# All 32 attention steps of a pre-norm block written out on every engine, in place of three, a loop of three, and five

## What was changed

`batches` calls each engine's `step` 32 times with a plain number. Before, the steps 0 to 2 and 27 to 31 were called so, and the steps 3 to 26 were eight turns of a loop whose body is three steps. `step`, and all that it calls, is unchanged; so is the loop of the expert part.

```diff
         def batches(eng, step):
 
 
-            for u in range(NBUF):
-                step(u, 0, u, 3)
-            with eng.Fori(1, B // NBUF - 1) as r:
-                for u in range(NBUF):
-                    step(r * NBUF + u, r, u, 3)
-            for i in range(B - 2 - NBUF, B):
+            for i in range(B):
                 step(i, i // NBUF, i % NBUF, min(3, B - 1 - i))
```

## The computation

```python
# attention, on layernorm(x)
q_blhd = jnp.einsum('bld,dhk->blhk', x_bld, Wq)
latent_bll = jnp.einsum('bld,dc->blc', x_bld, Wkv_down)
k_blhd = jnp.einsum('blc,chk->blhk', latent_bll, Wk_up)
v_blhd = jnp.einsum('blc,chk->blhk', latent_bll, Wv_up)
attn = jnp.einsum('bqhd,bkhd->bhqk', q_blhd, k_blhd) / jnp.sqrt(HD)
attn = jax.nn.softmax(jnp.where(mask, attn, neg_inf), axis=-1)   # causal
y_blhd = jnp.einsum('bhqk,bkhd->bqhd', attn, v_blhd)
return jnp.einsum('bqhd,hdo->bqo', y_blhd, Wout)
...
# experts, on layernorm(x) with x = x + attention
logits = xf @ gate_w.T + gate_b
logits = logits * jax.lax.rsqrt(ms + eps) * rms_w
gates = jax.nn.softmax(logits / TEMPERATURE, axis=-1)
g, idx = jax.lax.top_k(gates, TOP_K)
norm_g = masked / (masked + 1e-06)
h = jax.nn.gelu(jnp.einsum('nd,edh->neh', xf, w1) + b1, approximate=False)
y = jnp.einsum('neh,ehd->ned', h, w2) + b2
out = (y * norm_g[:, None, None]).sum(axis=1)
```

## Baseline

| | |
|---|---|
| time, median of 3 | 1049.78 us (1049.01 to 1050.37) |
| the profiled execution's own time | 1048.26 us |
| its span in the profile | 1046.5 us |
| instructions | 25388 |
| TensorE busy | 971.3 us (93%) |
| VectorE busy | 809.5 us (77%) |
| ScalarE busy | 642.1 us (61%) |
| GpSimd busy | 521.3 us (50%) |
| mean granted TensorE clock | 0.948 |
| attention steps / expert part | up to about 660 us / from there on |

### Profiler output for the unedited kernel

The page is one execution under the profiler, slowest core; times in us unless marked ns, Lnnn a source line. Parts: engine busy times, 40 slices in busy tenths (PEclk is TensorE's granted clock), DMA queues, the critical chain, the costliest instruction groups (busy, mean ns, idle before and its releaser), DMA issues. The chain is left out here.

```text
span 1046.5 us, 25388 instructions
## 1 busy us (share of the span) xinstructions
PE 971.3 (93%) x7822; PEld 790.6 (76%) x7822; DVE 809.5 (77%) x3274; ACT 642.1 (61%) x989; POOL 521.3 (50%) x483
## 2 busy tenths in 40 slices
PE   5499999989898989989899987899999999999997
PEld 5377777877777878778777764688888888888885
DVE  4699997978787878879688985577777777777775
ACT  3045553645445545446355553688888888888886
POOL 2148674765565746647557666333433333333440
PEclk9589998989898998989899988999999999999999
DMA  9534554444353543535445430000000000000000
GB/s 278 136 84 119 129 130 98 118 117 113 94 132 102 130 110 94 136 95 123 106 106 133 114 83 23 21 11 11 11 10 10 10 20 10 10 10 10 10 11 21
DMA packets 55188, 80.87 MB, mean 77 GB/s; under 512 B 9828, under 2 KB 40580, under 8 KB 55108
## 3 DMA queue, kind: packets, MB, share of 16 engines
q1 hardware_dynamic: 51892, 78.96, 29.9%
q10 hardware_dynamic: 3216, 1.07, 0.4%
HBM read 7.64 MB, written 4.19 MB: 11 GB/s over the span
## 5 line engine op out<-in xcount | busy, mean ns | idle before, releaser
L571 DVE CUSTOM_DVE_ANT_0 scores_q<-scores_q,mask 128x128 f32<-128x128 f32 x1008 | 323.5, 390 | 7.4 <-PE scores_q L874 5.0
L663 DVE TENSOR_TENSOR Qstack<-probs,Qstack 128x512 fp32r<-128x512 f32 x256 | 176.8, 691 | 91.0 <-ACT probs L509 89.6
L450 ACT ACTIVATE probs<-scores_k 128x1536 f32<-128x1536 f32 x126 | 182.9, 1452 | 69.8 <-PE scores_k L889 69.0
L969 PE MATMUL bank<-Qstack 128*128 128x512 f32 x768 | 218.2, 392 | 4.9 <-DVE Qstack L663 4.8
L327 POOL TENSOR_SCALAR_AFFINE_SELECT probs<-probs 128x512 f32<-128x512 f32 x256 | 160.5, 650 | 66.8 <-ACT probs L450 66.7
L969 PEld LDWEIGHTS bank<-Qstack 128*128 128x128 f32 x768 | 143.3, 188 | 39.3 <-issue 7.4
L507 ACT ACTIVATE Qstack<-scores_q,b_col 128x512 fp32r<-128x512 f32 x192 | 132.3, 689 | 44.6 <-PE scores_q L962 29.5
L440 ACT ACTIVATE O<-bank 128x256 f32<-128x256 f32 x128 | 46.2, 382 | 155.0 <-PE bank L903 129.8
L571 DVE DVE_READ_ACCUMULATOR2_ANT qmax<- 128x1 f32 x1024 | 140.6, 137 | 0.7
L509 ACT ACTIVATE probs<-scores_q,b_col 128x512 f32<-128x512 f32 x192 | 130.7, 681 | 0.0
L962 PE MATMUL scores_q<-q_hi,Qstack 128*128 128x512 f32 x384 | 123.4, 403 | 0.0
(11 more groups left out here) (157 smaller groups left out, 1724.9 us busy)
## 6 DMA issues: line engine op xcount, KB each, us to landing
Qstack<-q_hi SPq DMA_DIRECT2D x256, 128.0 KB, 2.3
Qstack<-q_lo SPq DMA_DIRECT2D x128, 128.0 KB, 2.3
rdb<-rden SPq DMA_DIRECT2D x128, 128.0 KB, 2.1
out<-probs SPq DMA_DIRECT2D x16, 256.0 KB, 2.3
w_raw<-in_L_ffn_w SPq DMA_DIRECT2D x1, 1024.0 KB, 11.2
X<-in_L_attn_x_bld SPq DMA_DIRECT2D x1, 768.0 KB, 6.4
probs<-in_L_attn_Wq SPq DMA_DIRECT2D x1, 512.0 KB, 4.1
probs<-in_L_attn_Wout SPq DMA_DIRECT2D x1, 512.0 KB, 7.7
```

The source lines that it names most:

```text
L450: act.activation(Pr[(NG * u + t) % PR][:, 0:PG], bank[:, :, :].rearrange("p a q -> p (a q)"), ACT.Exp).then_inc(exp_done, 1)
L571: ins = dve.tensor_tensor_reduce(part, part, late, 1.0, MASKED, ALU.add, ALU.max, qmax[:, G * t + j, min(a_, 1):min(a_, 1) + 1])
L663: dve.tensor_tensor(h_lo[k % NH], hid[k % NH], h_hi[k % NH].bitcast(F32), ALU.subtract).then_inc(hlo_done, 1)
L969: ins = pe.matmul(sum_banks[u][:, :], ws[:, k, :], hs[k % NH], start=(k == 0 and m == 0), stop=(k == HC - 1 and m == 2))
```

## Forecast, written ahead of the run

The prediction took TensorE to bound the kernel, with VectorE not far behind. Removing seven turns of 5.5 us (17 us idle, some 21 us clock) gave 1049.8 - 38 = 1012 us, range 1007 to 1025.

## On the chip

Faster: a run takes 3.7% less time than it did.

The kernel with all steps written out takes 1010.74 us (median of 4, 1009.43 to 1010.81), where the kernel before takes 1049.39 us beside it. The ratio is 0.963, with a 95% interval of 0.9613 to 0.9647: 38.7 us less.

A forecast was written before the change was run, and what follows sets the result against it.

The forecast's parts named there:

- An undisturbed step takes 17.2 us, and straight code keeps that up.: Attention steps: one takes 17.2 us undisturbed; instructions in a straight line keep engines fed, so 21 steps would take 361 us.
- The other outcome that the prediction named: The 24 written-out steps each stall 5.5 us as a turn does, adding 94 us, giving 1143 us; chance of slower 0.04.
- The two divides that give the 17.2 us belong to straight code.: Divides at 133.10 and 150.30 us, early in attention: taken as already straight code, giving the undisturbed step of 17.2 us.
- Seven turns cost 5.5 us each, 38 us.: Attention loop, 21 steps: 399.6 us against 361 us; the excess is 17 us TensorE idle and some 21 us lower clock.
- Both the idle time and the clock loss hang on the turn.: Behind each loop turn: TensorE's extra idle of 2.5 us and its clock loss of 3 us both depend on the turn.
- The change removes every turn on every engine.: Attention loop: all its turns go on every engine; the feed-forward part keeps its own loop and its time.
- The steps become the same instructions with constants in place of register values.: The loop's 24 attention steps: same instructions, constants for register values, nothing added to a step.
- Some us may be left, of a clock loss or a late instruction.: After the change: part of the clock loss returning from another stall, or late instructions here and there, some us in all.

## Afterwards

### Why the prediction was right

The main cause of the gain: VectorE no longer turns back in its program. Behind each of seven turns its first operation, the reciprocal of the sums, started 2.0 to 2.6 us later than in other steps; TensorE, which bounds these steps, stood idle for it 2.2 to 2.8 us and then ran for a while at the lower clock. With VectorE alone written out, and the other four engines still in their loops, the kernel took 1009.73 us, as fast as with all written out (1010.74 us); with VectorE alone in the loop it took 1048.55 us, against 1049.39 us before.

- **An undisturbed step takes 17.2 us, and straight code keeps that up.** It held. The 21 steps between the divides at 149.89 and 511.88 us took 361.99 us, 17.24 us each. Most are 17.11 to 17.17 us apart, and now and then one takes 17.4 to 17.7 us, 1.6 us too much in all. The other outcome that the prediction named, straight code that is not delivered fast enough over a long stretch, did not come about anywhere.
- **The two divides that give the 17.2 us belong to straight code.** This reading was wrong, and it did no harm. The kernel divides the output of a sequence one step later, so the divides at 133.10 and 150.30 us stand in the steps 4 and 5, in the first pass through the loop's body. What shows straight code at full pace in the kernel before are the divides at 549.87, 566.99, 584.14 and 601.28 us, the last three of them in written-out steps, 17.12 to 17.15 us apart.
- **Seven turns cost 5.5 us each, 38 us.** The 21 steps gave back 37.6 us, and the whole span 38.8 us. Within the 38 us the prediction took TensorE's idle time from one turn and put it at 17 us; the seven waits are 18.5 us in all, less the usual 0.3 us each 16.4 us, so that some 21 us are left for the clock, as it said.
- **Both the idle time and the clock loss hang on the turn.** The prediction had this from their order in time. That idle time alone brings the clock down was shown by a stall put into the written-out kernel: an added reciprocal on VectorE in seven steps, with no loop in the attention steps, left TensorE idle 2.0 us each time, and the clock fell to half behind it. That run took 1036.17 us, 25.4 us more than without the stalls; 14.3 us are idle time, and the other 11 us are put down to the clock. The Trainium skill, "TensorE: Matmul & The Clock Gate", section "HAM oscillation — how this bites in real kernels", tells of the same course for waits on a DMA of about 3 to 5 us: each wait lets the clock fall, and the next work starts at 1.2 GHz. The trace agrees on the course, with a wait on VectorE in place of a DMA, and with a shorter one: 0.54 granted in the 7 us from 0.6 us behind an idle time of 2.03 us, that is 1.2 GHz for nearly all of them, and 1.00 (2.4 GHz) over the 60 us ahead.
- **The change removes every turn on every engine.** True, but only VectorE's counted. The prediction read the late start on VectorE, but did not say whether the turns of the others cost too, and its sum did not need it. A turn of TensorE, ScalarE, GpSimd or SyncE costs nothing that the runs can measure: the kernel with only VectorE written out still has all of them.
- **The steps become the same instructions with constants in place of register values.** They do, and this is not where the time went. With VectorE's loop body doubled to six steps, three turns and as many register steps as before, the kernel took 1024.53 us: 4.6 to 4.9 us for each turn left, a little less than the 5.5 us, and nothing for the steps.
- **Some us may be left, of a clock loss or a late instruction.** Nothing to speak of was: over the steps of the loop the granted clock stays at 1.00. The time is 1.3 us below the 1012 us, no more than the four executions differ among themselves (1009.43 to 1010.81 us).

What a turn waits for is told by the DMA queues that carry instructions, 8 and 14. With the other engines alike, queue 14 brings 57 packets with seven turns of VectorE, 45 with three and 36 with none: three packets of about 8 KB (0.47 MB in 57) for each turn. In the kernel before one of them starts at each turn just as VectorE's last operation ends and a second one 1.0 to 1.4 us later, and VectorE's next operation starts 2.2 to 2.4 us after that. The Trainium skill, "Runtime: NRT & Kernel Launch", section "Instruction fetch mechanics", says that a taken branch to a place outside the part of the program that the engine holds makes it fetch that part by DMA before it goes on. By that rule, the trace agrees: packets are fetched anew at each turn, and VectorE shows 3.0 to 3.8 us of idle time that no other engine's work ended. That the fetch, and not the branch itself, fills these microseconds is inferred from this and was not tried separately.

The same turn is free on the other four engines, and it brings no packets there. With VectorE alone written out, and the other four still turning, queue 14 brings a packet every 22 to 27 us in the loop's steps with none grouped at the turns, and queue 8 brings none between 161 and 531 us. This fits with the fetch as the cause, too. Why these engines need no fetch is not shown; that queue 8 serves TensorE's program, the longest, is a guess. For GpSimd and ScalarE a late start could also hide: between 120 and 560 us of the kernel before GpSimd waits 126.5 us in 23 waits for one copy of ScalarE, and ScalarE 50.2 us in 23 waits for TensorE's transposes.

### What to carry to other kernels

Look at the first instruction of a loop's body on every engine: idle time put down to "issue" that comes back once per turn is the price of the turn, and it matters on the engine that the bounding one waits for at that place. Written-out steps that already run beside the loop give the time that all steps would take. Where the size of the program matters, writing out the one engine that stalls gives the whole gain, and a longer loop body gives a part of it, about in proportion to the turns saved (four of seven turns gave 27 of 42 us); and a wait of TensorE of some 2 us is to be counted with the clock that it costs afterwards, here about as much again (11 to 12 us beside 14.3 us, and 21 us beside 16.4 us).

### What the runs showed of the hardware

- A turn of VectorE's loop cost 3.0 to 3.8 us until its next operation, of which 1.2 us would have been waited there anyway.
- At each of seven such turns two packets of about 8 KB came over the queue that carries instructions between the end of VectorE's last operation (less 0.2 us) and its next one. Turns of the other four engines brought no packets and cost nothing that could be measured.
- An idle time of TensorE of 2.0 to 2.8 us, in a stretch that ran at 2.4 GHz, went each time, 24 times in four kernels, with a stretch at 1.2 GHz of some 3, 7 or 10 us. The seven behind the added reciprocals, 37.5 us together, cost 11 to 12 us beside 14.3 us of idle time; the seven in the kernel before, 58 us together, cost about 21 us beside 16.4 us of idle time.
- The length of the idle time alone did not set the length of the stretch: behind 2.01 to 2.06 us it was 3, 7 or 10 us. It went with the moment at which the clock fell: over 2 us after the end of the idle time it was short, and 0.35 us or more before that end it was long.
- In the written-out kernel, between 100 and 560 us, the only idle time put down to "issue" is ahead of weight loads of TensorE, at most 0.4 us at a time; VectorE, ScalarE and GpSimd show none.
